# First routed feed-forward: its tile loop takes the 128-row tiles in pairs

## The chip, the cores and the metric

One core of a Trainium2 chip runs one program. The metric is device time in microseconds (us) for one execution, lower is better; of several executions the median is taken. TensorE (PE), VectorE (DVE), ScalarE (ACT), GpSimd (POOL) and SyncE (SP) each run their own instruction stream and meet through semaphores. PEld is TensorE's loading of a stationary operand, which can lie beside a running matmul. SP and POOL issue the transfers (DMAs) of the part that matters here.

## What is computed

The reference is a perceiver block of six residual steps on x of 64 x 32 x 256 numbers (2048 rows of 256, all float32). The third one is the step of this study, a feed-forward with 32 experts of which each row uses one:

```python
logits = x_flat @ router_w.T + router_b
routed_idx = jnp.argmax(logits, axis=-1)
def expert_mlp(w1, b1, w2, b2):
    h = jax.nn.relu(x_flat @ w1 + b1)
    return jax.nn.relu(h @ w2 + b2)
y_all = jax.vmap(expert_mlp)(weights1, bias1, weights2, bias2)
out_flat = y_all[routed_idx, jnp.arange(n)]
```

w1 is 256 x 64 and w2 is 64 x 256 for each expert. x_flat is the layer-normalised x, and out_flat is added to x.

## The kernel before, in words

The program runs its steps one after another, with a barrier of all engines between them: two small attentions, the first feed-forward (`routed_ffn0`), a cross attention over a context of 64 x 257 rows, one more small attention, and a second feed-forward (`routed_ffn1`).

`routed_ffn0` has two parts. In the first, the router, every row gets an expert and a slot in a table `x_slots0` in HBM, in which the rows of one expert stand together and each expert's share is padded to whole tiles of 128 rows. The table is first filled with zeros by one DMA, and then the 2048 rows (with a row number as 257th value) are scattered into it by 16 indirect DMAs of POOL (L932). There are `TILES0` tiles, the most that 2048 rows and 32 experts can need: 47. E32 holds the expert of each tile.

The second part is the tile loop, from L935 on. Each tile goes through these steps, with the names used later:

- **SP** (L961 to L975): wait until the tile that used the same buffers 8 tiles ago has been projected (`s_y`), read the tile's expert number into a register (L968), issue the load of that expert's weights `WB` (L969, 192.5 KB), then the load of the tile's 128 rows `XS` (L973, 128.5 KB). There are NB = 8 buffers of each.
- **PE** `turn(t)` (L987): two 128 x 128 transposes of the rows into PSUM, `pX`.
- **DVE** `rows_across` (L1019): copies pX to SBUF, `XT`; then `pad_row` (L1024) and `row_known` (L1031) work out the row of the output to which each slot belongs (padding slots get rows of their own).
- **PE** `hidden(t)` (L996): the first product into `pH`, 64 partitions x 128. A float32 matmul is two instructions in the trace, so this is 4 instructions of 128 columns.
- **ACT** (L1049): relu with bias from pH into `HT`.
- **PE** `out(t)` (L1003): the second product into `pY`, 2 instructions of 256 columns, with 65 rows (64 hidden values and a row of ones for the bias).
- **ACT** (L1056): relu from pY into `Y`.
- **POOL** (L1063): an indirect DMA that scatters Y's 128 rows into `y_rows0` in HBM.

PE's order is written out: in round t it does turn(t), hidden(t-1), out(t-2). pX, XT, pH, HT and pY are double-buffered. After the loop SP waits for all scatters (L975), loads the rows back in 4 DMAs (L978), and DVE adds them to x (L1041).

Of the kernel before, what the change touches and what calls it, by code (L numbers as in the profile page):

```python
# [24 lines left out]
P = 128  # L25
# [683 lines left out]
TILES0 = (TOK + NE0 * (P - 1)) // P  # L709
# [3 lines left out]
def routed_ffn0(nc, tag, X, g, dram):  # L713
# [5 lines left out]
    with ExitStack() as ctx:  # L719
# [8 lines left out]
        HT = [sb(f"hidden_t{i}", [H0 + 1, P]) for i in range(2)]  # L728
# [3 lines left out]
        with ExitStack() as ctx2:  # L732
# [38 lines left out]
            with nc.Block() as block:  # L771
# [48 lines left out]
                def _(dve):  # L820
# [35 lines left out]
                    for i in range(2):  # L856
                        nc.vector.memset(HT[i][H0:H0 + 1, :], 1.0)
# [78 lines left out]
        with ExitStack() as ctx3:  # L936
            a3 = Scope(nc, ctx3, tag + "e")
            NB = 8
            XS = [a3.sb(f"xs{i}", [P, XE]) for i in range(NB)]
            WB = [a3.sb(f"w_expert{i}", [P, FW]) for i in range(NB)]  # L940
            XT = [a3.sb(f"xt{i}", [P, KT, P]) for i in range(2)]
            Y = [a3.sb(f"y{i}", [P, D]) for i in range(NB)]
            ID = [a3.sb(f"row{i}", [P, 1], U32) for i in range(NB)]
            PR = [a3.sb(f"pad_row{i}", [P, 1]) for i in range(2)]
            YR = a3.sb("y_rows", [P, TILES, D])
            s_xs = [a3.sem(f"slots_loaded{i}") for i in range(NB)]
            s_wb = [a3.sem(f"expert_loaded{i}") for i in range(NB)]
            s_ys = [a3.sem(f"y_scattered{i}") for i in range(NB)]
# [3 lines left out]
            pX = [a3.ps(f"pX{i}", [P, KT, P]) for i in range(2)]  # L952
            pH = [a3.ps(f"pH{i}", [H0, P]) for i in range(2)]
            pY = [a3.ps(f"pY{i}", [P, D]) for i in range(2)]
            N = TILES0

            def uses(t):

                return 16 * (t // NB + 1)

            with nc.Block() as block:  # L961
                @block.sync
                def _(sp):
                    for t in range(N):
                        i = t % NB
                        if t >= NB:
                            sp.wait_ge(s_y, t - NB + 1)
                        e = sp.value_load(E32[0:1, t:t + 1], min_val=0, max_val=NE0 - 1)  # L968
                        sp.dma_start(WB[i][:, :], dram["ffn0_w"][bass.ds(e, 1)].rearrange("a p n -> p (a n)")  # L969
                                     ).then_inc(s_wb[i], 16)  # L970
                        if t >= NB:
                            sp.wait_ge(s_id, t - NB + 1)
                        sp.dma_start(XS[i][:, :], xs[t * P:(t + 1) * P, :]).then_inc(s_xs[i], 16)  # L973
                    for i in range(NB):
                        sp.wait_ge(s_ys[i], 16 * len(range(i, N, NB)))  # L975
# [6 lines left out]
                def _(pe):  # L982
                    def turn(t):
                        pe.wait_ge(s_xs[t % NB], uses(t))
                        wait(pe, s_te, t - 1)
                        for k in range(KT):
                            mm = nc.tensor.transpose(pX[t % 2][:, k, :], XS[t % NB][:, k * P:(k + 1) * P],  # L987
                                                     g["ident"][:, :])
                        mm.then_inc(s_t, 1)

                    def hidden(t):
                        pe.wait_ge(s_wb[t % NB], uses(t))
                        pe.wait_ge(s_te, t + 1)
                        wait(pe, s_hr, t - 1)
                        for k in range(KT):
                            mm = nc.tensor.matmul(pH[t % 2][:, :], WB[t % NB][:, k * H0:(k + 1) * H0],  # L996
                                                  XT[t % 2][:, k, :], start=(k == 0), stop=(k == KT - 1))
                        mm.then_inc(s_h, 1)

                    def out(t):  # L1000
                        pe.wait_ge(s_hr, t + 1)
# [4 lines left out]
                    for t in range(N + 2):  # L1006
                        if t < N:
                            turn(t)
                        if 0 <= t - 1 < N:
                            hidden(t - 1)  # L1010
# [1123 lines left out]
```

## Time and profile before

| | us |
|---|---|
| median of 3 runs | 1969.39 |
| the runs | 1963.25, 1969.39, 1969.78 |
| the profiled execution | 1963.34 |
| its span in the trace | 1961.6 |
| the tile loop in it, first SP issue to the first load back | 351.4 to 482.5 |

The profiled execution is close to the lowest of the three runs and 6 us below their median. Its own time is 1.7 us above its span. A busy time is the sum of an engine's instructions in a stretch; "PEclk" is the clock that TensorE was granted as a share of 2.4 GHz, so 0.50 is 1.2 GHz. "Idle before ... <-" names what an engine waited for. Records of PE matmuls run until their result is out, so that a matmul's record overlaps the next one's by some 0.2 us, and the spacing of their starts is the rate.

### The profile page before, as it was taken

Reading aid. Unit: us, or ns where it says so; the run is one execution under the profiler, and the core shown is the slowest. Engines: PE = TensorE matmul, PEld = TensorE weight load, DVE = VectorE, ACT = ScalarE, POOL = GpSimd, SP = SyncE. Lnnn points to the kernel's source line nnn. Section 1 sums busy time; section 2 is a strip of 40 time slices with the busy share of each in tenths; the row PEclk is TensorE's granted clock in tenths of the full one; section 3 lists DMA queues with packets and bytes.
Section 4 is the critical chain, followed back from the end, with each engine's and each line's share of the span. In section 5 each row is a group of like instructions: output and inputs, shape, how many; then the busy total and the mean of one; then the engine's idle time right before and its main releaser. Section 6 shows DMA issues by size and latency. Waiting matters only on the chain. (4 is left out here: it accounts for less than half of the span.)

```text
span 1961.6 us, 39082 instructions
## 1 busy us (share of the span) xinstructions
PE 1629.3 (83%) x13714; PEld 1195.6 (61%) x13715; DVE 940.4 (48%) x2638; ACT 713.1 (36%) x1607; POOL 608.0 (31%) x584
## 2 busy tenths in 40 slices
PE   6788743797489999999999999776507999999997
PEld 4555533464387878788787878454404555566554
DVE  3577644222376757667575766267311222222222
ACT  4243311222365656566665656332101111111111
POOL 3355422233142515243342513244260111111111
PEclk9798865555699999999999999887558999999999
DMA  4000032554420313121121311100893111111111
GB/s 134 14 3 3 3 89 75 176 173 147 131 81 28 95 32 88 38 69 54 54 72 35 89 32 55 28 3 2 264 401 109 24 22 22 22 22 24 22 22 14
DMA packets 120211, 135.72 MB, mean 69 GB/s; under 512 B 18500, under 2 KB 113476, under 8 KB 118052
## 3 DMA queue, kind: packets, MB, share of 16 engines
q1 hardware_dynamic: 108884, 115.50, 19.5%
q0 software_dynamic: 10176, 17.65, 3.9%
q8 instruction: 75, 1.23, 0.3%
q10 hardware_dynamic: 1040, 1.05, 0.2%
q14 instruction: 36, 0.29, 0.0%
HBM read 102.92 MB, written 31.24 MB: 68 GB/s over the span
## 5 line engine op out<-in xcount | busy, mean ns | idle before, releaser
L1194 PE MATMUL L1x_pS<-L1x_ctx_t_parts,L1x_queries_to_context 128*128 128x258 f32 x1536 | 209.9, 287 | 1.0 <-DVE L1x_queries_to_context L1372 1.0
L1194 PE MATMUL L1x_pM<-L1x_qt_parts,L1x_ctx_parts 128*128 128x512 f32 x768 | 196.9, 405 | 11.6 <-DVE L1x_qt_parts L1421 10.0
L1544 POOL TENSOR_TENSOR L1x_ctx_t_parts<-L1x_ctx_t,L1x_ctx_t_parts 128x514 fp32r<-128x514 f32 x64 | 83.3, 1301 | 395.1 <-ACT L1x_ctx_t_parts L1497 395.0
L1194 PEld LDWEIGHTS L1x_pS<-L1x_ctx_t_parts,L1x_queries_to_context 128*128 128x128 f32 x1536 | 196.7, 191 | 5.7 <-issue 1.2
L1976 POOL DMA_INDIRECT out<-L1fe_y,L1fe_rows x39 | 60.7, 1558 | 423.3 <-DVE L1fe_y L2024 412.5
L1194 PEld LDWEIGHTS L1x_pM<-L1x_qt_parts,L1x_ctx_parts 128*128 128x128 f32 x768 | 140.7, 189 | 51.9 <-DVE L1x_qt_parts L1421 15.4
L1958 ACT ACTIVATE all_x<-L1fe_pG 128x512 f32<-128x512 f32 x78 | 46.6, 597 | 333.3 <-PE L1fe_pG L1906 333.3
L1511 ACT ACTIVATE L1x_probs<-L1x_pS,L1x_neg_max 128x257 f32<-128x257 f32 x256 | 121.5, 475 | 105.3 <-DVE L1x_neg_max L1414 101.4
L1929 PE MATMUL L1fe_pY<-L1f_w_experts,all_x 128*128 x624 | 144.9, 385 | 9.3 <-ACT all_x L1966 9.2
L1906 PE MATMUL L1fe_pG<-L1f_w_experts,all_x 128*128 x312 | 148.6, 599 | 1.2 <-DVE all_x L1986 1.2
L1906 PE MATMUL L1fe_pU<-L1f_w_experts,all_x 128*128 x312 | 147.4, 595 | 0.0
L1929 PEld LDWEIGHTS L1fe_pY<-L1f_w_experts,all_x 128*128 128x128 f32 x624 | 115.3, 190 | 32.5 <-issue 18.4
L2017 DVE COPY all_x<-L1fe_pH 128x512 f32<-128x512 f32 x39 | 27.0, 692 | 225.0 <-PE L1fe_pH L1916 225.0
L1421 DVE TENSOR_TENSOR L1x_qt_parts<-L1x_pA,L1x_qt_parts 128x512 fp32r<-128x512 f32 x128 | 87.2, 686 | 72.7 <-ACT L1x_qt_parts L1469 72.7
L1414 DVE TENSOR_REDUCE L1x_neg_max<-L1x_pS 128x1 f32<-128x257 f32 x256 | 106.1, 418 | 20.9 <-PE L1x_pS L1194 20.8
L1906 PEld LDWEIGHTS L1fe_pU<-L1f_w_experts,all_x 128*128 128x128 f32 x312 | 56.7, 191 | 78.6 <-issue 78.5
L651 POOL TENSOR_TENSOR L_s<-L_s,L_mx 128x512 f32<-128x512 f32 x48 | 53.1, 1123 | 159.6 <-DVE L_mx L524 159.1
L1431 DVE TENSOR_SCALAR L1x_probs<-L1x_probs,L1x_recips 128x257 f32<-128x257 f32 x256 | 95.5, 416 | 4.6
L1906 PEld LDWEIGHTS L1fe_pG<-L1f_w_experts,all_x 128*128 128x128 f32 x312 | 59.6, 192 | 60.3 <-issue 58.4
L1535 POOL TENSOR_TENSOR L1x_ctx_parts<-L1x_ctx,L1x_ctx_parts 128x512 fp32r<-128x512 f32 x64 | 82.0, 1281 | 46.0 <-ACT L1x_ctx_parts L1503 46.0
L1372 DVE SCALAR_TENSOR_TENSOR L1x_queries_to_context<-L1x_pS,L1x_queries_to_context 128x256 fp32r<-128x256 f32 x160 | 57.1, 417 | 64.6 <-ACT L1x_queries_to_context L1458 63.7
L1258 PE MATMUL L1x_pA<-all_ident,L1x_probs 128*128 128x128 f32 x512 | 70.3, 275 | 18.5 <-DVE L1x_probs L1431 18.5
(242 smaller groups left out, 3040.7 us busy)
## 6 DMA issues: line engine op xcount, KB each, us to landing
L1x_ctx_t<-in_ctxT SPq DMA_DIRECT2D x64, 257.0 KB, 2.7
L1x_ctx<-in_ctx SPq DMA_DIRECT2D x64, 256.0 KB, 2.7
L1f_w_experts<-in_ffn_gu SPq DMA_DIRECT2D x8, 2048.0 KB
L0fe_w_expert<-in_ffn_w SPq DMA_DIRECT2D x47, 192.5 KB, 2.4
L1x_ctx_last_rows<-in_ctx_last SPq DMA_DIRECT2D x64, 128.0 KB, 3.1
L1f_w_experts<-in_ffn_d SPq DMA_DIRECT2D x8, 1024.0 KB
x_slots<-L0fr_zeros SPq DMA_DIRECT2D x1, 6039.5 KB, 24.7
L0fe_xs<-x_slots SPq DMA_DIRECT2D x47, 128.5 KB, 2.5
```

The source lines that it names most:

```text
L1194: mm = nc.tensor.matmul(out, lhs(x), rhs(y), start=(first and n == 0), stop=(last and n == len(PARTS) - 1))
L1258: mm = nc.tensor.transpose(pA[k][:, t * P:(t + 1) * P], PRv[:, i, t, k * P:(k + 1) * P], g["ident"][:, :])
L1372: ins = nc.vector.scalar_tensor_tensor(out=Gr[:, 1, m, :, h * L:(h + 1) * L], in0=src, scalar=XD ** -0.5, in1=Gr[:, 0, m, :, h * L:(h + 1) ...
L1414: nc.vector.tensor_reduce(NM[:, i, t:t + 1], pS[t][:, 0:SK], AX.X, ALU.max, negate=True).then_inc(s_nm, 1)
L1421: nc.vector.tensor_tensor(PTr[:, 1, k, :], pA[k][:, :], PTr[:, 0, k, :].bitcast(F32), ALU.subtract).then_inc(s_plo, 1)
L1431: nc.vector.tensor_scalar(PRv[:, i, t, :], PRv[:, i, t, :], RC[:, i, t:t + 1], None, ALU.mult).then_inc(s_p, 1)
L1511: nc.scalar.activation(PRv[:, i, t, :], pS[t][:, 0:SK], ACT.Exp, bias=NM[:, i, t:t + 1], accum_out=SM[:, i, t:t + 1]).then_inc(s_e, 1)
L1535: nc.gpsimd.tensor_tensor(CXr[:, i, 1], CX[:, i, :, :], CXr[:, i, 0].bitcast(F32), ALU.subtract).then_inc(s_cxl, 1)
L1544: nc.gpsimd.tensor_tensor(CTr[:, i, 1, :, 0:SK], CT[:, :, :], CTr[:, i, 0, :, 0:SK].bitcast(F32), ALU.subtract).then_inc(s_ctl, 1)
L1906: mm = nc.tensor.matmul(bank[n][:, :], XST[:, i, k, :], W[:, bass.ds(e * WE + (k * 2 * F1 + off + n * 512), 512)], start=(k == 0), stop=(k ...
L1929: mm = nc.tensor.matmul(pY[:, :], HT[:, f, :], W[:, bass.ds(e * WE + (GU + f * D), D)], start=(f == 0), stop=(f == FT1 - 1))
L1976: pool.indirect_dma_start(out, bass.IndirectOffsetOnAxis(ap=ID[:, t:t + 1], axis=0), Y[:, t % 2, :], None, bounds_check=P + TOK - 1, oob_i ...
```

## The change

The loop of the second part takes two tiles, a pair u, in each round. There are N = TILES0 // 2 rounds, and TILES0 is rounded up to an even number, 48. Buffers for rows are now 4 of double size (PB = 4), weights still 8 single ones. Every step's wait and semaphore counts pairs. SP waits once per pair, reads and issues the first tile's weights, then the second tile's, and then one load with both tiles' rows (257 KB). PE does four transposes, eight hidden instructions and four out instructions per round; the wait for the second tile's weights stands inside `hidden`. The copy to XT is one of 512 elements, pad_rows and rows_known are one instruction each for two tiles, ACT evicts pH in two instructions (two biases) and pY in one of 512. POOL still issues one scatter per tile. PE's order is the same in pairs: turn(u), hidden(u-1), out(u-2).

```diff
-TILES0 = (TOK + NE0 * (P - 1)) // P
+TILES0 = -(-(TOK + NE0 * (P - 1)) // (2 * P)) * 2
...
-                    for t in range(N):
-                        i = t % NB
-                        if t >= NB:
-                            sp.wait_ge(s_y, t - NB + 1)
-                        e = sp.value_load(E32[0:1, t:t + 1], min_val=0, max_val=NE0 - 1)
-                        sp.dma_start(WB[i][:, :], dram["ffn0_w"][bass.ds(e, 1)].rearrange("a p n -> p (a n)")
-                                     ).then_inc(s_wb[i], 16)
-                        if t >= NB:
-                            sp.wait_ge(s_id, t - NB + 1)
-                        sp.dma_start(XS[i][:, :], xs[t * P:(t + 1) * P, :]).then_inc(s_xs[i], 16)
+                    for u in range(N):
+                        if u >= PB:
+                            sp.wait_ge(s_y, u - PB + 1)
+                        for t in (2 * u, 2 * u + 1):
+                            e = sp.value_load(E32[0:1, t:t + 1], min_val=0, max_val=NE0 - 1)
+                            sp.dma_start(WB[t % NB][:, :], dram["ffn0_w"][bass.ds(e, 1)].rearrange("a p n -> p (a n)")
+                                         ).then_inc(s_wb[t % NB], 16)
+                        if u >= PB:
+                            sp.wait_ge(s_id, u - PB + 1)
+                        sp.dma_start(XS[u % PB][:, :, :], xs[2 * u * P:(2 * u + 2) * P, :].rearrange("(j p) d -> p j d", p=P)
+                                     ).then_inc(s_xs[u % PB], 16)
...
+                    def hidden(u):
+                        pe.wait_ge(s_te, u + 1)
+                        wait(pe, s_hr, u - 1)
+                        for j in range(2):
+                            w = WB[(2 * u + j) % NB]
+                            pe.wait_ge(s_wb[(2 * u + j) % NB], 16 * uses(u))
+                            for k in range(KT):
+                                mm = nc.tensor.matmul(pH[u % 2][:, j, :], w[:, k * H0:(k + 1) * H0],
+                                                      XT[u % 2][:, j, k, :], start=(k == 0), stop=(k == KT - 1))
                         mm.then_inc(s_h, 1)
...
+                    for u in range(N + 2):
+                        if u < N:
+                            turn(u)
+                        if 0 <= u - 1 < N:
+                            hidden(u - 1)
+                        if u >= 2:
+                            out(u - 2)
...
+                    for t in range(TILES0):
+                        u, j = t // 2, t % 2
+                        if j == 0:
+                            pool.wait_ge(s_ye, u + 1)
+                            pool.wait_ge(s_id, u + 1)
+                        pool.indirect_dma_start(ys, bass.IndirectOffsetOnAxis(ap=ID[u % PB][:, j:j + 1], axis=0),
+                                                Y[u % PB][:, j, :], None).then_inc(s_ys[u % PB], 16)
```

## Rows read from the trace of the kernel before

**Rows 1.** Busy time by stretch: us, PE, PEld, DVE, ACT, POOL, PEclk, DMA share, GB/s.
```profile
70.00:80.00 10.00, 10.00 (x123) 6.69 (x124) 9.27 (x27) 7.73 (x14) 8.18 (x10) 1.00 0.05 14
...
370.00:460.00 90.00, 90.00 (x275) 57.50 (x275) 23.96 (x102) 25.49 (x69) 32.47 (x34) 0.50 0.59 178
```

**Rows 2.** Timeline of a steady round of the loop: start us, us, engine, line.
```profile
401.15 1.22 PE L1003 MATMUL L0fe_pY<-L0fe_w_expert,L0f_hidden_t 65*128 65x256 f32 x2
402.17 0.63 PE L987 MATMUL L0fe_pX<-all_ident,L0fe_xs 128*128 128x128 f32 x2
402.73 1.12 PE L996 MATMUL L0fe_pH<-L0fe_xt,L0fe_w_expert 128*64 128x128 f32 x4
403.11 0.34 SPq L969 DMA_DIRECT2D L0fe_w_expert<-in_ffn_w  x1
403.49 0.43 SPq L973 DMA_DIRECT2D L0fe_xs<-x_slots  x1
403.78 1.22 PE L1003 MATMUL L0fe_pY<-L0fe_w_expert,L0f_hidden_t 65*128 65x256 f32 x2
```

**Rows 3.** Timeline of the loop's end, PE, ACT, POOL and SP.
```profile
476.81 2.08 PE L1003 MATMUL L0fe_pY<-L0fe_w_expert,L0f_hidden_t 65*128 65x256 f32 x4
...
478.73 0.95 POOL L1063 DMA_INDIRECT y_rows<-L0fe_y,L0fe_row  x1 [1.25 <-ACT L0fe_y L1056]
478.93 0.38 ACT L1056 ACTIVATE L0fe_y<-L0fe_pY 128x256 f32<-128x256 f32 x1 [0.47 <-PE L0fe_pY L1003]
479.99 0.96 POOL L1063 DMA_INDIRECT y_rows<-L0fe_y,L0fe_row  x1 [0.30 <-issue]
482.53 0.93 SPq L978 DMA_DIRECT2D L0fe_y_rows<-y_rows  x2
```

**Rows 4.** Groups by line within 352 to 482: busy, mean ns of one, idle before.
```profile
L996 PEld LDWEIGHTS L0fe_pH<-L0fe_xt,L0fe_w_expert 128*64 128x64 f32 x188 | 33.6, 218 | 15.9 <-issue 15.9
L1003 PEld LDWEIGHTS L0fe_pY<-L0fe_w_expert,L0f_hidden_t 65*128 65x128 f32 x94 | 23.8, 313 | 15.4 <-issue 15.2
L1019 DVE COPY L0fe_xt<-L0fe_pX 128x256 f32<-128x256 f32 x47 | 20.0, 425 | 111.1 <-PE L0fe_pX L987 111.1
L1056 ACT ACTIVATE L0fe_y<-L0fe_pY 128x256 f32<-128x256 f32 x47 | 18.0, 383 | 36.7 <-PE L0fe_pY L1003 36.7
L1049 ACT ACTIVATE L0f_hidden_t<-L0fe_pH,L0fe_w_expert 64x128 f32<-64x128 f32 x47 | 17.0, 362 | 99.9 <-PE L0fe_pH L996 99.9
```

**Rows 5.** Groups of the last stage, evictions of 512 elements from PSUM, same columns.
```profile
L1958 ACT ACTIVATE all_x<-L1fe_pG 128x512 f32<-128x512 f32 x78 | 46.6, 597 | 333.3 <-PE L1fe_pG L1906 333.3
L2017 DVE COPY all_x<-L1fe_pH 128x512 f32<-128x512 f32 x39 | 27.0, 692 | 225.0 <-PE L1fe_pH L1916 225.0
```

**Rows 6.** Timeline of SP's first loads and PE's first transposes.
```profile
351.41 0.37 SPq L969 DMA_DIRECT2D L0fe_w_expert<-in_ffn_w  x1
351.83 0.43 SPq L973 DMA_DIRECT2D L0fe_xs<-x_slots  x1
353.04 0.35 SPq L969 DMA_DIRECT2D L0fe_w_expert<-in_ffn_w  x1
...
354.14 0.69 PE L987 MATMUL L0fe_pX<-all_ident,L0fe_xs 128*128 128x128 f32 x2 [35.70 <-DMA L0fe_xs<-x_slots]
...
358.24 0.34 SPq L969 DMA_DIRECT2D L0fe_w_expert<-in_ffn_w  x1
358.62 0.43 SPq L973 DMA_DIRECT2D L0fe_xs<-x_slots  x1
359.79 0.34 SPq L969 DMA_DIRECT2D L0fe_w_expert<-in_ffn_w  x1
```

**Rows 7.** Row loads' time from issue to landing: whole loop, then median within 361 to 371.
```profile
DMA to landing us min/median/max: 2.3/2.5/4.7
...
L0fe_xs<-x_slots SPq DMA_DIRECT2D x6, 128.5 KB, 3.2
```

**Rows 8.** The same within 452 to 457; then loads of 257 KB in cross attention.
```profile
L0fe_xs<-x_slots SPq DMA_DIRECT2D x2, 128.5 KB, 4.2
...
L1x_ctx_t<-in_ctxT SPq DMA_DIRECT2D x63, 257.0 KB, 2.7
```

**Rows 9.** The last scatters' time to landing, within 478 to 493.
```profile
y_rows<-L0fe_y,L0fe_row POOLq DMA_INDIRECT x2, 2.4
```

**Rows 10.** Router: the last DVE steps that grow with TILES0, and POOL's release.
```profile
325.00 1.66 DVE L893 TENSOR_TENSOR L0fr_tile_past<-L0fr_tile_no,L0fr_first_tile 1x1457 f32<-1x1457 f32 x1
326.69 1.66 DVE L896 TENSOR_REDUCE L0fr_tile_expert_f<-L0fr_tile_past 1x47 f32<-1x1457 f32 x1
...
POOL x_slots L932 <- DVE L0f_slots L891: 28.2, 1, 28.2
```

**Rows 11.** SP's waits within 352 to 482: us in total, times, longest.
```profile
SPq L968 <- PE L0fe_pY L1003: 35.9, 35, 1.1
```

More of the change, by code:

```diff
@@ L1000, in out, with turn @@
[L1000 to L1012 removed]
+                    def turn(u):
+                        pe.wait_ge(s_xs[u % PB], 16 * uses(u))
+                        wait(pe, s_te, u - 1)
+                        for j in range(2):
+                            for k in range(KT):
+                                mm = nc.tensor.transpose(pX[u % 2][:, j, k, :], XS[u % PB][:, j, k * P:(k + 1) * P],
+                                                         g["ident"][:, :])
+                        mm.then_inc(s_t, 1)
@@ new lines, in out @@
+                    def out(u):
+                        pe.wait_ge(s_hr, u + 1)
+                        wait(pe, s_ye, u - 1)
+                        for j in range(2):
+                            mm = nc.tensor.matmul(pY[u % 2][:, j, :], HT[u % 2][:, j, :],
+                                                  WB[(2 * u + j) % NB][0:H0 + 1, KT * H0:KT * H0 + D],
+                                                  start=True, stop=True)
+                        mm.then_inc(s_y, 1)
+                    for u in range(N + 2):
[5 more added lines that the diff above has]
+                            out(u - 2)
@@ new lines, in pad_rows, with rows_known @@
+                    def pad_rows(u):
+                        wait(dve, s_id, u - 1)
+                        nc.vector.scalar_tensor_tensor(out=PR[u % 2][:, :], in0=XS[u % PB][:, :, D], scalar=0.0,
+                                                       in1=PAD[:, 2 * u:2 * u + 2], op0=ALU.is_equal, op1=ALU.mult
+                                                       ).then_inc(s_pr, 1)
+                    def rows_known(u):
+                        dve.wait_ge(s_pr, u + 1)
+                        if u >= PB:
+                            dve.wait_ge(s_ys[u % PB], 32 * uses(u - PB))
+                        nc.vector.tensor_tensor(ID[u % PB][:, :], PR[u % 2][:, :], XS[u % PB][:, :, D], ALU.add
@@ L1032, in row_known @@
                                                 ).then_inc(s_id, 1)
-                    for t in range(N):
-                        rows_across(t)
-                        pad_row(t)
-                        row_known(t)
+                    for u in range(N):
+                        rows_across(u)
+                        pad_rows(u)
+                        rows_known(u)
                     for c in range(PASSES):
```

104 lines of the change are left out of this document (38 added, 66 removed).

## The prediction

> **What bounds the loop now.** I read first the busy time by stretch: in the loop's steady part PE is busy 90.00 us of 90, DVE, ACT and POOL at most 36%, and the granted clock is 0.50, the 1.2 GHz level [rows 1]. So the loop goes at PE's pace, and its length counts in full, because barriers stand on both sides. The timeline gives that pace: groups of out, turn and hidden start at 401.15, 402.17, 402.73 and the next out at 403.78 [rows 2], so a tile takes 1.02 + 0.56 + 1.05 = 2.63 us. Not all of it is matmul. At the loop's end two outs follow each other in one group of four instructions that lasts 2.08 us, against 1.22 for two [rows 2, 3]: two more instructions of 256 columns cost 0.86. An out is thus 0.86, a turn (two of 128 columns) 0.43, a hidden (four of 128) 0.86: 2.15 us a tile. The other 0.48 is lost at the three changes of group: 1.02 - 0.86 = 0.16 in out, 0.56 - 0.43 = 0.13 ahead of hidden, 1.05 - 0.86 = 0.19 ahead of out. The groups by line agree: ahead of hidden and out the weight load stood idle 15.9 and 15.4 us, for nothing that the profile shows [rows 4].
>
> Beside PE there is the return of a buffer. SP fills buffers 8 tiles deep: in most rounds it waits about 1 us for an out (35 waits, 35.9 us) [rows 11] and then loads for a tile whose turn comes five rounds, 13 us, later. A row load lands in 2.5 us, at worst 4.7 [rows 7]; it is hidden by a wide margin.
>
> **Part by part.**
>
> PE, group changes: halved per tile, since a round still has three. A round of a pair is P0 = 2 x 2.15 + 0.48 = 4.78 us instead of 5.26. The wait for the second weights inside hidden I cost at nothing: turn's weight load carries a wait too and no time shows ahead of it beyond out's own 0.16 [rows 2]; if it cost another change it would be 0.13 to 0.19 a round.
>
> The 48th tile, so that there are 24 whole pairs: 47 x 2.63 = 123.6 before, 24 x 4.78 = 114.7 after: 8.9 less if PE never waits.
>
> Evictions: two DVE copies of 0.43 become one of 0.69, two ACT evictions of 0.38 one of 0.60 [rows 4, 5]. In a round of 4.78 ACT then has 2 x 0.36 + 0.60 = 1.3, DVE about 1.1, POOL 2 x (0.95 + 0.30) = 2.5 [rows 3]. All stay under PE, so this gains nothing in the steady rounds. pad_rows and rows_known lie on DVE behind the copy, hidden as well.
>
> Router: 31 more elements in two DVE steps of 1.66 us, some 0.03 each, run while POOL scatters and SP waits for that [rows 10]; the zero fill grows by a 47th long before POOL's first scatter, which DVE releases. Nothing.
>
> Return of a buffer, the step that turns: with four pair buffers SP may load pair u when out(u-4) is done, at the end of round u-2. turn(u) opens round u. Only round u-1, 4.78 us, lies between, where 13 us lay before. What has to fit in: out's end is known 0.20 after the next group starts (401.15 + 1.22 against 402.17), SP needs 0.74 to its first issue (402.37 to 403.11), 0.34 for it, 0.75 for the next register read (358.62 + 0.43 to 359.79), 0.34, and 0.04 to the row load, now the last of the three (the spacing 403.11, 0.34, 403.49) [rows 2, 6]. That is 2.41; with 0.04 from landing to PE it is 2.45 plus the landing. The landing of the 257 KB load isn't in this trace in that place. Low bound 2.5, the median of the half-sized one; a 257 KB load elsewhere takes 2.7; 3.2 is what row loads took while SP ran ahead without waiting; high bound 4.2 to 4.7, where they were late [rows 7, 8]. I take 3.0, between 2.7 and 3.2, because 642 KB now go out within 1.5 us of each other and two scatters lie beside them. R = 5.45 us then, over P0: PE will wait for rows.
>
> The price: round u ends at turn(u) + P0, and turn(u) starts R after the end of round u-2. So two rounds take P0 + R = 10.23 us, 5.11 each, 2.56 a tile, and most of the gain per tile has gone.
>
> Start: SP issues weights at 351.41, second weights 351.78 + 0.78, rows at about 352.95, landing 2.7 later: turn(0) at 355.7 instead of 354.14 [rows 6]. A pair of issues takes SP 2.6 us, so turn(1) is at 358.35 and turn(2) follows turn(1) and hidden(0): 358.35 + 0.86 + 0.13 + 1.72 + 0.19 = 361.25. turn(3) = 366.0. Twenty rounds on, turn(23) = 366.0 + 10 x 10.23 = 468.3. Round 23 ends at 473.1, the two without a turn add 3.75 and 1.72, and 0.20 to out's signal: 478.8, where it was 478.89 [rows 3].
>
> End: ACT 0.04 later and for 0.60, 0.28 to POOL, which now has two scatters to issue, 0.95 + 0.30 apart, and 2.4 to landing [rows 3, 9]: 478.8 + 4.6 = 483.4, against 479.99 + 2.4 = 482.4. So +1.0.
>
> Late landings: row loads were late around 382 and 453, and nobody waited. Now each is in R. A median of 4.2 instead of 2.5 over two loads [rows 8], and a second spell like it: +2, between 0 and 5.
>
> Sum: +3 us on the profiled 1963.3 is 1966.3, on the median 1969.4 it is 1972.4. The runs of before span those 6 us, so I give 1970 and count differences against the median.
>
> **What two rules of the skill say.** Row loads took 2.3 us and more however little else ran [rows 7]. The Trainium skill, "DMA: Bandwidth & Descriptors", section "Rules for kernel authors", advises both to coalesce small transfers and to issue a DMA early and wait on it late. By the first the change pays, by the second it costs, as it gives up most of the rounds between issue and use; the trace lets me price only the second, since no one waits for the number of transfers. By the skill alone the sum would be the -6 of the case without waits.
>
> **Rivals.**
>
> PE never waits for rows. If landing stays at or under 2.3, R is within P0. turn(23) = 366.0 + 20 x 4.78 = 461.6, the loop ends 6.7 earlier than in my sum of +1.0, so -5.7. For it: 2.3 does occur; against: it belongs to a load of half the size with one weight load ahead. At landing 2.5 it would be -4.
>
> Slower, by the row load queued behind two weight loads and two scatters: each us of landing costs ten, once every two rounds. Landing at 4.2 gives 1.0 + 12 + 2 = +15, at 4.7 +20, so 1984 to 1989. It decides from a landing of about 3.7, where the total reaches +10. For it: 3.2 already while SP issued 321 KB every 1.56 us, against 642 KB within 1.5 us now [rows 6, 7]; against: steady rounds reach only 0.59 of the DMA engines [rows 1].
>
> The change doesn't do what it says: the 0.48 stays per tile, because it belongs to the matmuls' weights and not to the group. P0 = 5.26 and two rounds 10.71: +4.8 on my sum, about +8, still within 0.5%.
>
> The clock rises. PE at 1.2 GHz for all of 120 us though it is busy throughout; elsewhere 10.00 of 10 at 1.00 [rows 1]. Were the pairs to bring 2.4 GHz, P0 = 2.15 + 0.48 = 2.63, two rounds 8.08, ten of them 21.5 less, some 2 more at both ends: -21, 1948. Against: being busy without a break evidently isn't enough here, and the pairs change no matmul's shape. The Trainium skill, "TensorE: Matmul & The Clock Gate", section "Why this matters for your kernels", says that TensorE kept busy continuously reaches full clock, by which this rival would be likely; the trace of the loop does not agree.
>
> **Chances.** My forecast (rows awaited, landing 2.5 to 3.7, -4 to +10, the third rival within it) 0.68; PE never waits 0.15; slower through the landing 0.13; clock 0.04. A measurement of this kernel can tell about 0.5% from no change, 9.8 us. Faster 0.04, same 0.83, slower 0.13. The range leaves out the clock and the worse half of the slow case: from -6 on a run near 1967 to +13: 1961 to 1982.
>
> **What would show it.** Right, the trace shows turn waiting for the row load in most rounds from the fifth pair on, by 0.3 to 1 us; rounds alternating or averaging about 5.1 us; row loads issued 2.4 us after the turn that follows their out and landing in about 3.0; group changes of 0.13 to 0.19 three times a round; PEclk 0.50; the first transposes at 355.7, and loads back issued at about 483.5 to 486. Wrong, it shows no such wait and rounds of 4.8, or landings of 4 and more, or a PEclk above 0.50 in the loop. A wait of PE for copies or ACT would break the sum altogether.

## The result and the profile after

| | before | after |
|---|---|---|
| median, beside each other on one chip | 1966.07 (5 runs) | 1980.75 (1974.76 to 1982.76, 5 runs) |
| ratio after / before, 95% interval | | 1.0062 [1.0038, 1.0085] |
| the same, measured again beside experiments | 1963.85 (19 runs) | 1971.14 (1968.13 to 1978.45, 6 runs), 1.0034 [1.0021, 1.0047] |
| span of the profiled execution | 1961.6 | 1978.7, and 1976.4 the second time |
| loop, first weight issue to first load back | 131.1 | 132.2, and 136.3 the second time |

The change costs a third to two thirds of a per cent. 1980.75 lies inside the range given, 1961 to 1982, near its upper end; the likeliest case had been "no change", and the first measurement is slower by 0.62%. Part of that is luck: the prediction counted from a median of 1969.39, and beside the changed kernel the kernel before had 1966.07, so the difference is 14.7 us where the range ended at +13. In the second measurement it is 7.3. The loop had been forecast at 134.1 us and came out at 132.2 and 136.3. That looks like a hit, but the terms below it are not those of the sum, and most of the program's extra time does not lie in the loop at all.

**PE waits for rows.** Waits of the loop (us in total, times, longest us), of PE alone from 372 us on, and the landing of the row loads:

```profile
PE L0fe_pX L990 <- DMA L0fe_xs<-x_slots: 63.3, 16, 37.5
PEld L0fe_pX L990 <- DMA L0fe_xs<-x_slots: 72.7, 19, 37.8
...
PE L0fe_pX L990 <- DMA L0fe_xs<-x_slots: 23.2, 13, 3.6
...
DMA to landing us min/median/max: 2.8/3.7/5.1
```

The first wait, 37.5 us, is the idle time before the loop, as before [rows 6]. Without it and the first rounds' waits, 23.2 us in 13 waits are left, where the loop before had PE busy without a break [rows 1]. The landing is at the bottom: 3.7 us in the median for the load of 257 KB, 2.5 for the half-sized one before [rows 7].

**One round at the old clock.** Timeline of PE and SP (start, duration, engine, line):

```profile
378.27 1.11 PE L990 MATMUL L0fe_pX<-all_ident,L0fe_xs 128*128 128x128 f32 x4 [3.63 <-DMA L0fe_xs<-x_slots]
...
381.21 2.08 PE L1009 MATMUL L0fe_pY<-L0fe_w_expert,L0f_hidden_t 65*128 65x256 f32 x4
383.08 1.06 PE L990 MATMUL L0fe_pX<-all_ident,L0fe_xs 128*128 128x128 f32 x4
384.02 1.44 SPq L970 DMA_DIRECT2D L0fe_w_expert<-in_ffn_w  x2
384.07 1.97 PE L1001 MATMUL L0fe_pH<-L0fe_xt,L0fe_w_expert 128*64 128x128 f32 x8
385.50 0.43 SPq L974 DMA_DIRECT2D L0fe_xs<-x_slots  x1
385.96 2.08 PE L1009 MATMUL L0fe_pY<-L0fe_w_expert,L0f_hidden_t 65*128 65x256 f32 x4
388.87 1.11 PE L990 MATMUL L0fe_pX<-all_ident,L0fe_xs 128*128 128x128 f32 x4 [0.82 <-DMA L0fe_xs<-x_slots]
```

A round without a wait is 383.08 - 378.27 = 4.81 us, against two rounds of 2.63 before [rows 2]. The buffer's return can be read off: out ends at 381.21 + 2.08 = 383.29, SP issues weights 0.73 later, the rows at 385.50, and PE goes on at 388.87, after a landing of 3.3. The prediction counts R from the start of the next group, here 383.08, so R = 5.79 us. Two rounds, 378.27 to 388.87, took 10.60, which is P0 + R.

**But the clock moved.** Busy time by stretch (columns as in [rows 1]), with nearly the whole loop in the last line:

```profile
370.00:377.00 7.00, 4.64 (x28) 3.52 (x27) 1.70 (x6) 2.42 (x6) 3.06 (x4) 0.98 0.42 118
385.00:397.00 12.00, 10.95 (x37) 7.55 (x35) 1.99 (x7) 2.42 (x6) 4.93 (x6) 0.50 0.64 180
425.00:431.00 6.00, 3.05 (x19) 2.15 (x17) 0.92 (x3) 1.81 (x4) 3.65 (x4) 1.00 0.57 165
360.00:480.00 120.00, 92.19 (x369) 67.01 (x369) 22.10 (x72) 26.68 (x67) 40.05 (x42) 0.69 0.61 175
```

It goes back and forth between 0.50 and 1.00; the mean is 0.69, while the loop before stayed at 0.50 throughout [rows 1]. At 1.00 a group of turns takes about 0.5 us, hidden 1.0 and out 1.1, and PE then simply waits longer for rows:

```profile
425.37 0.60 PE L990 MATMUL L0fe_pX<-all_ident,L0fe_xs 128*128 128x128 f32 x4
425.90 1.09 PE L1001 MATMUL L0fe_pH<-L0fe_xt,L0fe_w_expert 128*64 128x128 f32 x8
426.92 1.13 PE L1009 MATMUL L0fe_pY<-L0fe_w_expert,L0f_hidden_t 65*128 65x256 f32 x4
431.18 0.33 PE L990 MATMUL L0fe_pX<-all_ident,L0fe_xs 128*128 128x128 f32 x1 [3.14 <-DMA L0fe_xs<-x_slots]
```

**The loop's end.** With the last rounds at 1.00, PE is done at 481.01 + 1.99 = 483.0 and POOL is late: its last scatters follow each other at its own 1.27 us.

```profile
477.33 0.66 PE L990 MATMUL L0fe_pX<-all_ident,L0fe_xs 128*128 128x128 f32 x4 [0.26 <-DMA L0fe_xs<-x_slots]
...
481.01 1.99 PE L1009 MATMUL L0fe_pY<-L0fe_w_expert,L0f_hidden_t 65*128 65x256 f32 x8
...
484.76 0.96 POOL L1075 DMA_INDIRECT y_rows<-L0fe_y,L0fe_row  x1 [0.30 <-issue]
486.03 0.96 POOL L1075 DMA_INDIRECT y_rows<-L0fe_y,L0fe_row  x1 [0.30 <-issue]
487.30 0.96 POOL L1075 DMA_INDIRECT y_rows<-L0fe_y,L0fe_row  x1 [0.30 <-issue]
489.78 1.48 SPq L980 DMA_DIRECT2D L0fe_y_rows<-y_rows  x3
```

**Outside the loop.** The profiled span grew by 17.1 us. 6.2 of it lie ahead of the loop's first issue (351.4 to 357.6), and 5.9 of these already ahead of this feed-forward's own first load (275.00 before, 280.87 after), in code that the change doesn't touch and that runs before it. The other profiles below have the loop's first issue anywhere from 350.5 to 357.5, the kernel before with deeper buffers at 356.0, so nothing ties these 6.2 us to the change. 1.1 lies in the loop. 6.2 lies in the cross attention, from its first to its last matmul into L1x_pM, 687.5 before and 693.7 after, and this comes back in the second profile of the changed kernel (693.1). The third attention adds 3.5, the last stage and the seams the small rest.

The cross attention has no changed line. What differs is the queue that brings code. Packets and MB of it within 667 to 1147 us, the kernel before first, then after:

```profile
q14 instruction: 1, 0.01, 0.0%
...
q14 instruction: 26, 0.21, 0.1%
```

That is about five in each of the middle passes of a loop over the context. And where a pass begins, ACT is late. Its last instruction of one pass and the first of the next, before and after:

```profile
692.99 0.61 ACT L1503 CAST L1x_ctx_parts<-L1x_ctx 128x512 fp32r<-128x512 f32 x1
693.50 1.57 ACT L1449 ACTIVATE L1x_qt_parts<-L1x_pS,L1x_bq 128x256 fp32r<-128x256 f32 x4
```

```profile
698.62 0.61 ACT L1515 CAST L1x_ctx_parts<-L1x_ctx 128x512 fp32r<-128x512 f32 x1
701.07 1.57 ACT L1461 ACTIVATE L1x_qt_parts<-L1x_pS,L1x_bq 128x256 fp32r<-128x256 f32 x4 [1.84 <-PE L1x_pA L1230]
```

0.51 us from the one start to the next before, 2.45 after. PE then waits for DVE's part of the same tensor, a wait that the kernel before doesn't have (within 667 to 1147 us: in total, times, longest):

```profile
PE L1x_pS L1230 <- DVE L1x_qt_parts L1373: 3.6, 5, 0.8
```

The profile names PE for ACT's 1.84 us, as the last thing that it can see; that the instruction itself had not arrived is an inference from the packets. By a count over the two programs, waits that stand by themselves included, the paired loop has 64 fewer ACT instructions than the loop before (119 against 183), so all later code of ACT stands that much earlier; this was the first thing to test.

### The profile page after: what moved, and what is told of

It is laid out like the page before. It is cut to its first block and busy times, and to the rows that moved or that the text cites. A ratio compares the mean times of both kernels' runs of the same rounds, so it can differ in the third digit from the quotient of the medians.

```text
span 1978.7 us, 38813 instructions
## 1 busy us (share of the span) xinstructions
PE 1609.6 (81%) x13722; PEld 1190.7 (60%) x13723; DVE 929.2 (47%) x2569; ACT 706.6 (36%) x1585; POOL 609.1 (31%) x585
## 3 DMA queue, kind: packets, MB, share of 16 engines
q10 hardware_dynamic: 1040, 1.05, 0.2%
```

## The experiments

All ratios are to the kernel before on the same chip in the same job: 1963.85 us for the first four, 1966.98 for the next four, 1964.44 for e9 to e11, 1963.22 for e12. "Loop" is always from the first weight issue to the first load back; e6 and e11 issue a row load 1.4 us ahead of that, which it leaves out. Loop, PEclk and cross attention are read from the one profiled execution, the time is a median, and the two need not go together: e1's profiled execution, 1978.45 us, was the slowest of its six, 7.3 above their median, and e4's, 1928.43, the slowest of its five, 5.8 above.

| | time, us | ratio | loop | PEclk in the steady part | cross attention |
|---|---|---|---|---|---|
| e1 changed kernel again | 1971.14 | 1.0034 [1.0021, 1.0047] | 136.3 | 0.50 and 1.00 | 693.1 |
| e2 with 64 more on ACT | 1963.8 | 1.0003 [0.9991, 1.0015] | 132.4 | 0.50 and 1.00 | 686.0 |
| e3 before, 64 more on ACT | 1971.07 | 1.0035 [1.0023, 1.0047] | 131.1 | 0.50 | 694.2 |
| e4 16 buffers | 1922.65 | 0.9785 [0.9772, 0.9798] | 83.6 | 1.00 | 694.6 |
| e5 before, 16 buffers | 1967.82 | 1.0002 [0.9988, 1.0017] | 131.3 | 0.50 | 685.9 |
| e6 rows first | 1946.48 | 0.9887 [0.9861, 0.9913] | 101.8 | 0.84 | 693.4 |
| e7 e4, PE one by one | 1935.24 | 0.9825 [0.9801, 0.9850] | 86.2 | 1.00 | 693.8 |
| e8 e4 and 68 on ACT | 1924.2 | 0.9781 [0.9764, 0.9798] | 84.4 | 1.00 | 686.9 |
| e9 e5 with a warm start | see below | | 116.1 | 1.00, then 0.50 | 688.7 |
| e10 e4, narrow evictions | 1939.93 | 0.9859 [0.9830, 0.9889] | 84.7 | 1.00 | 705.9 |
| e11 e8, rows first | 1918.29 | 0.9764 [0.9743, 0.9784] | 80.8 | 1.00 | 687.0 |
| e12 changed, PE one by one | 1988.27 | 1.0123 [1.0106, 1.0139] | 147.5 | 0.50 | 693.9 |

### The code behind the loop: e1, e2, e3

e1 is the changed kernel. e2 puts the 64 instructions back as copies of one element that nobody reads; e3 adds the same number to the kernel before, two per tile. The lines that e2 adds:

```diff
                             nc.scalar.activation(Y[v % PB][:, :, :], pY[v % 2][:, :, :], ACT.Relu).then_inc(s_ye, 1)
+                            for n in range(3 * v, min(3 * v + 3, 64)):
+                                nc.scalar.copy(FILL[:, n:n + 1], g["eps"][:, 0:1])
```

> The changed kernel once more, unaltered, for a second profile and as the base of the other runs. Theory A (most of the +14 us of the first profiles lies outside the tile loop: code fetches of ACT in the cross attention's loop, some 1 us in each of five passes, and phases of TensorE's clock): the tile loop, first weight load issued to first load back issued, again takes 132 us (before 131.1), turn waits for rows in most rounds, the cross attention from its first to its last context product takes 693.7 against 687.5. Rival B (the tile loop itself carries the loss): the loop is 8 us or more longer than before's 131. Total 1.006 of before by both.

> The changed kernel with 64 one-element copies added to ACT inside the tile loop, where ACT is idle most of the time; ACT's instructions after the loop stand again where they stood in the kernel before (the pairing had taken 64 of its 183 instructions away). Theory A: no code fetches in the middle passes of the cross attention, its context products take 687.5 again, total about 5 us under the changed kernel, the tile loop unchanged within 1 us. Rival B (those 6 us are chance or come from where the tables lie in HBM): the cross attention stays at 693 to 694 and the total stays within 2 us of the changed kernel.

> The kernel before with the same 64 one-element copies on ACT in its tile loop, so that ACT's later instructions move by as many places as the pairing moved them the other way (half of 128). The loop's rounds have idle time of ACT for them. Theory A: the cross attention's middle passes now fetch code and take 1 us more each, 693 instead of 687.5, total +5 us; the tile loop stays at 131. Rival B (fetching isn't the cause): total and cross attention as before.

Code packets within 667 to 1147 us, e2 first, then e3:

```profile
q14 instruction: 2, 0.02, 0.0%
...
q14 instruction: 26, 0.21, 0.1%
```

It works in both directions. With its 64 places filled, the changed kernel has no fetches in the middle passes, its cross attention takes 686.0 us and the whole is at 1.0003 [0.9991, 1.0015], the time of the kernel before. With 64 added, the kernel before, its loop unchanged at 131.1 us, gets the 26 packets, 694.2 us, and 1.0035. By the medians, then, this effect is as large as the loss that e1 measures, 0.34%: adding it costs 7.2 us (e3), removing it gives 7.3 back (e2). That nothing else adds to the loss is not shown, since the profiles of e1 and e2 differ by 15.9 us, of which the cross attention has 7.1, the loop 3.9 and the third attention 2.0. The first measurement's loss was 0.62%, and its further 0.28% has no experiment of its own, though the two intervals overlap. Which part of a pass's code is dropped and fetched again, and why this offset is the bad one, no run here tells.

### Depth and order of the loads: e4, e6

```diff
-            NB = 8
+            NB = 16
```

> The changed kernel with 8 pair buffers for rows and outputs and 16 for weights instead of 4 and 8, so that a load is issued as many tiles ahead as before. Theory of the prediction (a pair's load is on the path, R against P0): no waits of turn for rows after the first rounds, rounds of 4.78 us at the clock of 1.2 GHz and less where 2.4 GHz is granted, landings of 4 us without consequence; the tile loop takes 122 to 126 us instead of 132. Rival (the DMA engines can't carry more, or SP's issue sets the pace at 2.6 us a pair): waits for rows stay and the loop takes 130 or more. A second question is the clock: if turn's waits were what kept it at 1.2 GHz, more than a third of the loop is now at 2.4 GHz and it takes 100 to 115 us.

Busy time of e4 within 376 to 428, the landing of its row loads, and the starts of two rounds:

```profile
376.00:428.00 52.00, 48.71 (x297) 36.51 (x296) 16.63 (x54) 22.41 (x56) 34.96 (x37) 1.00 0.91 304
...
DMA to landing us min/median/max: 2.8/4.5/6.0
...
392.81 0.65 PE L990 MATMUL L0fe_pX<-all_ident,L0fe_xs 128*128 128x128 f32 x4
395.37 0.60 PE L990 MATMUL L0fe_pX<-all_ident,L0fe_xs 128*128 128x128 f32 x4
```

The loads land later than ever, 4.5 us, and hardly matter: within 366 to 430 us PE waits for rows 3.8 us in all. PE stays at 1.00 and a round takes 2.5 to 2.6 us when nothing stops it. The loop is shorter by 47 us than before and the time by 2.15%. It is also shorter than the 100 to 115 us expected for a clock that rises, and most of the gain is the clock: without waits at 0.50 the loop had been expected at 122 to 126 us. What is left is still mostly PE's own work: from turn(3) at 367.00 to turn(23) at 423.67 a round takes 2.83 us in the mean, of which 2.5 are PE's. Beside it little is free: the DMA engines have a share of 0.91 at 304 GB/s, against 0.59 and 178 before [rows 1], and POOL's two scatters of 1.27 us per pair nearly fill the round.

e6 keeps 8 buffers and moves SP's row load ahead of the two weight loads:

```diff
                         if u >= PB:
                             sp.wait_ge(s_y, u - PB + 1)
+                        if u >= PB:
+                            sp.wait_ge(s_id, u - PB + 1)
+                        sp.dma_start(XS[u % PB][:, :, :], ...).then_inc(s_xs[u % PB], 16)
                         for t in (2 * u, 2 * u + 1):
...
-                        if u >= PB:
-                            sp.wait_ge(s_id, u - PB + 1)
-                        sp.dma_start(XS[u % PB][:, :, :], ...).then_inc(s_xs[u % PB], 16)
```

> The changed kernel with each pair's row load issued ahead of its two weight loads. Theory (the row load lands late because it stands third in the queue, 3.7 us after its issue, and PE's transposes wait for it): it lands 2.5 to 3 us after its issue and about 1.5 us sooner after the buffer comes free, the waits for rows fall from 16 to 19 of 24 rounds to under 8, the clock is at 1.00 in more of the loop, and the loop takes 85 to 115 us instead of 132 to 136; ratio 0.980 to 0.997. Rival (the buffer's return through SP, not the place in the queue, is what counts, and with four pairs of buffers the weights now land late instead): the waits move from the transposes to the hidden matmuls, which run three rounds' work later and so should stand it; if they don't, the loop stays at 125 to 136 us and the ratio at 0.998 to 1.005.

Its steady part, the landing of the row loads, and PE's wait for them within 375 to 450:

```profile
376.00:440.00 64.00, 55.69 (x281) 41.17 (x279) 16.27 (x53) 20.63 (x52) 32.20 (x34) 0.84 0.81 245
...
DMA to landing us min/median/max: 2.6/3.7/5.1
...
PE L0fe_pX L990 <- DMA L0fe_xs<-x_slots: 12.1, 11, 2.4
```

The size is within what the theory gave, 101.8 us and 0.9887, but its reason was half wrong. The row load does not land sooner after its own issue when it is the first of three, still 3.7 us in the median; it is only issued earlier by what the two weight issues take, 1.5 us (384.02 to 385.50 in the round above). With that PE's waiting is about halved, 12.1 us against 23.2, and the clock is up for longer. So the place in the queue, to which the prediction's slow case and the expectation had put the late landing down, is not seen in it. It is not ruled out either, as e6's DMA engines are busier, 0.81 against 0.61; with 16 buffers, where the shares are closer (0.93 and 0.96), the landing is 4.6 us behind the weights (e8) and 4.4 ahead of them (e11).

### What raises the clock: e5, e7, e9, e12

Is it the depth by itself? e5 is the kernel before with NB = 16.

> The kernel before with 16 buffers instead of 8, tile by tile as it was. Theory (the time that the deep paired version took out of the loop came from TensorE's work in pairs, and the depth only let it through): the old loop is bound by PE's own 2.63 us per tile at a granted clock of 0.50, a wait of 0.03 us stands before its transposes, so deeper buffers have nothing to give: loop from the first weight load to the first load back 131 +- 2 us, clock 0.50 throughout, ratio 0.999 to 1.001. Rival (the depth alone does it: 8 buffers make small stops on PE, and without them the clock rises in the old loop too): loop 84 to 95 us with the clock at 1.00 in most of it, ratio 0.975 to 0.982.

```profile
370.00:480.00 110.00, 110.00 (x337) 70.14 (x336) 29.61 (x126) 31.29 (x84) 40.10 (x42) 0.50 0.57 169
```

No: busy 110.00 of 110 us, at 0.50, 131.3 us. Without the pairs, and with the start that this loop has by itself, the depth is worth nothing. The Trainium skill, "TensorE: Matmul & The Clock Gate", section "Why this matters for your kernels", would have TensorE at full clock when it is kept busy; this stretch does not agree.

Is it the grouping of PE's work? e7 keeps e4's depth, loads, pair waits and wide evictions, and lets PE go through a pair's tiles one by one:

```diff
-                    for u in range(N + 2):
-                        if u < N:
-                            turn(u)
-                        if 0 <= u - 1 < N:
-                            hidden(u - 1)
-                        if u >= 2:
-                            out(u - 2)
+                    for u in range(N + 2):
+                        steps = []
...
+                        for half in range(2):
+                            for s in steps:
+                                next(s, None)
```

> The deep paired version (16 buffers) with its waits, loads and evictions as they are, but PE goes through each pair's two tiles one by one: four transposes, four hidden matmuls, one output matmul, and again, so three changes of group per tile as in the kernel before. Theory (fewer changes of group per tile keep PE fuller and raise its clock): the clock stays at 0.50 for most of the loop and the loop takes 115 to 131 us, ratio 0.995 to 1.001. Rival (half the waits alone do it, and the grouping of PE's work gives only its 0.24 us per tile): the clock is at 1.00 in the steady part as in the deep version, the loop takes 84 to 95 us, ratio 0.978 to 0.984.

```profile
376.00:434.00 58.00, 57.56 (x317) 38.55 (x316) 18.40 (x60) 24.23 (x60) 37.76 (x40) 1.00 0.90 291
```

The theory falls, and so it seems the grouping with it: 1.00 throughout, loop 86.2 us. The profile is of one of four executions: three took 1931.41 to 1935.83 us at a mean clock of 0.891 to 0.893, and the fourth 1961.18 at 0.879. The fourth counts in the median of the table and not in the ratio, and it was not profiled; that its loop lost the clock, as e9's below, is likely but not shown. But this kernel differs from e5 at its start too: its first rounds are transposes and hidden matmuls without an out among them, and the clock rose there. So e9 gives e5 such a start, 32 matmuls of 128 columns in a row ahead of the loop:

```diff
+                    for n in range(32):
+                        nc.tensor.matmul(pX[n % 2][:, n % KT, :], g["ident"][:, :], g["ident"][:, :], start=True, stop=True)
                     for t in range(N + 2):
```

> The tile-by-tile loop with 16 buffers, and ahead of it 32 matmuls of 128 by 128 by 128 on TensorE back to back, whose results nobody reads, while the first rows are on their way. Without them this loop ran 131.3 us at 0.50. Theory (the level of the clock in this loop depends on how TensorE's work starts, since in the paired versions the first rounds are long runs of transposes and hidden matmuls without an output matmul between them; once up it stays up if nothing stops it): the clock goes to 1.00 during the extra matmuls, the loop then runs at about 1.4 us per tile as the ungrouped paired one did and takes 86 to 95 us with up to 5 us of delay at its start, ratio 0.978 to 0.985. Rival (half the waits per tile are what keeps the clock up): it falls back to 0.50 within the first rounds and stays there, the loop takes 131 to 138 us, ratio 1.000 to 1.004.

```profile
395.22 0.70 PE L1003 MATMUL L0fe_pY<-L0fe_w_expert,L0f_hidden_t 65*128 65x256 f32 x2
398.65 0.69 PE L987 MATMUL L0fe_pX<-all_ident,L0fe_xs 128*128 128x128 f32 x2 [2.73 <-DMA L0fe_xs<-x_slots]
...
360.00:390.00 30.00, 28.05 (x167) 19.44 (x166) 12.60 (x54) 12.31 (x33) 14.37 (x15) 1.00 0.84 252
400.00:460.00 60.00, 60.00 (x184) 38.21 (x183) 15.90 (x68) 17.17 (x46) 21.16 (x23) 0.50 0.57 168
```

Both expectations were half right. The tile-by-tile loop, at 0.50 from end to end in e5, runs at 1.00 once it has been started so, at 1.43 us a tile. Then PE waits 2.73 us for rows, the clock falls, and in the 60 us that follow, busy without a break, it does not come back. The executions of this kernel took 1921.51, 1950.86, 1951.72 and 1956.67 us, the first with a mean clock of 0.902 and the others of 0.880 to 0.882; only the last was profiled, so for the first a loop that never fell is likely but not shown. For such a spread no ratio is given. Whether the kernel before with its 8 buffers would hold 1.00 after such a start was not tried.

The changed kernel did come back, again and again. e12 asks whether this is the grouping: the changed kernel with its 8 buffers and e7's order of PE.

> The changed kernel (8 buffers, pair waits, wide evictions) with only TensorE's order undone: it goes through a pair's two tiles one by one, three changes of group per tile. Open is why the clock rose nine times inside the paired loop and not once inside a tile-by-tile loop that had started at 0.50. Theory (the grouping of TensorE's work raises it: in a loop at 0.50 one by one, rounds of 2 times 2.62 us are as before): the clock is up at most near the start, where rounds hold no output matmul, and stays at 0.50 for the rest; two rounds take 5.24 plus a return of 2.45 and a landing of 3.7 us, 11.4, and the loop 134 to 142 us against 132 to 136 of the changed kernel, ratio 1.004 to 1.010. Rival (pair waits alone do it): the clock is up in a third or more of the loop as in the changed kernel, the loop takes 130 to 137 us, ratio 1.002 to 1.006.

```profile
370.18 0.70 PE L1013 MATMUL L0fe_pY<-L0fe_w_expert,L0f_hidden_t 65*128 65x256 f32 x2
374.08 0.69 PE L990 MATMUL L0fe_pX<-all_ident,L0fe_xs 128*128 128x128 f32 x2 [3.20 <-DMA L0fe_xs<-x_slots]
...
385.38 0.69 PE L990 MATMUL L0fe_pX<-all_ident,L0fe_xs 128*128 128x128 f32 x2 [0.55 <-DMA L0fe_xs<-x_slots]
386.00 1.12 PE L1003 MATMUL L0fe_pH<-L0fe_xt,L0fe_w_expert 128*64 128x128 f32 x4
387.05 1.22 PE L1013 MATMUL L0fe_pY<-L0fe_w_expert,L0f_hidden_t 65*128 65x256 f32 x2
388.06 0.63 PE L990 MATMUL L0fe_pX<-all_ident,L0fe_xs 128*128 128x128 f32 x2
388.63 1.12 PE L1003 MATMUL L0fe_pH<-L0fe_xt,L0fe_w_expert 128*64 128x128 f32 x4
389.68 1.22 PE L1013 MATMUL L0fe_pY<-L0fe_w_expert,L0f_hidden_t 65*128 65x256 f32 x2
390.69 0.63 PE L990 MATMUL L0fe_pX<-all_ident,L0fe_xs 128*128 128x128 f32 x2
...
396.84 0.69 PE L990 MATMUL L0fe_pX<-all_ident,L0fe_xs 128*128 128x128 f32 x2 [0.70 <-DMA L0fe_xs<-x_slots]
...
376.00:480.00 104.00, 97.43 (x288) 57.61 (x288) 16.55 (x54) 21.84 (x54) 33.54 (x35) 0.50 0.53 154
```

Here the theory holds, for PE's order is all that differs from the changed kernel. The clock was up for 6.8 us in the first rounds, fell in a wait for rows of 3.20 us, and then stayed at 0.50 for the rest. Two rounds, 385.38 to 396.84, take 11.46 us where 11.4 had been worked out. The loop is 5 us longer than the upper end expected: twelve times 11.4 is 137, and what start and end take beyond their rounds had been put too low. Against e1 the grouping is worth 11 us of the loop in the profiles: about 6 for the changes of group, 0.48 us in every second round, and the rest for the clock. By the ratios it is worth more, 17 us, as e1's profiled execution was a slow one. Together: a suitable start brought the clock up in either order (e7, e9, e12), waits of 2.73 and 3.20 us took it away (e9, e12) where 1.15 (e9) and 1.2 (e4) had not, and only with PE's work in pairs was it seen to come back in mid-loop. Why the pairs do that and single tiles don't, with the same matmuls, is not settled.

### What else is in the 47 us: e8, e10, e11

e8 is e4 with 68 copies on ACT in the manner of e2.

> The deep paired version with 68 one-element copies on ScalarE spread over its rounds, so that the code behind the loop stands on ScalarE where it stood before. Theory (the extra code fetches of the cross attention cost 6 to 7 us and have to do with where ScalarE's instructions lie): cross attention back to 686 to 688 us from 694.6, fetches 36 to 40 packets in all, loop unchanged at 83 to 86 us, time about 1915 us, ratio 0.974 to 0.976. Rival (the fetches depend on the timing of the loop and not on the position): cross attention stays at 693 to 695 us, ratio 0.978 to 0.980.

The cross attention is back at 686.9 us, as the theory has it, and the code packets within 667 to 1147 us are 2. The ratio, though, is 0.9781 where e4 had 0.9785, which is the rival's range: the 8 us do not show in it. In its profile the loop began 5 us later than in e4's, in the part where starts vary from profile to profile; the two ran in different jobs, each against its own runs of the kernel before. e11 doesn't settle it: its loop is 2.8 us shorter than e4's and its cross attention 7.6, but by the ratios it is only 4 us faster. So in the deep kernels the repair shows in the stage and not in the time, and why is open.

e10 is e4 with two narrow copies on DVE and two narrow evictions of pY per pair.

```diff
-                            nc.scalar.activation(Y[v % PB][:, :, :], pY[v % 2][:, :, :], ACT.Relu).then_inc(s_ye, 1)
+                            for j in range(2):
+                                ins = nc.scalar.activation(Y[v % PB][:, j, :], pY[v % 2][:, j, :], ACT.Relu)
+                            ins.then_inc(s_ye, 1)
```

> The deep paired version with two narrow copies on VectorE and two narrow evictions of the output on ScalarE per pair in place of the wide ones; waits, loads and TensorE's order as they are. Theory (the wide evictions lie beside TensorE's and the queues' work): the loop takes 83 to 87 us as with wide ones (83.6 and 84.4), ratio 0.977 to 0.980. Rival (at the full clock a pair's round is 2.56 us and the two engines' turns come onto the path): the round grows by the 0.1 to 0.4 us that two narrow operations take more than a wide one, loop 86 to 92 us, ratio 0.980 to 0.983.

The loop takes 84.7 us, between e4's 83.6 and the rival's 86, and lies with the theory: the wide evictions bring at most 1 us. The ratio missed, 0.9859. Most of the miss lies again behind the loop: the cross attention takes 705.9 us instead of 694.6, in a kernel with 24 more instructions on ACT and on DVE than e4. A second offset, worse than the first, is the likely reading, but it isn't shown: within 667 to 1147 us e10 has 23 code packets, as many as e4, and both engines' code moved.

e11 puts the helpful edits together: 16 buffers, the row load first, 68 copies on ACT.

> The three edits that helped together: 16 buffers, the row load ahead of the weights, ScalarE's later code where it stood. Theory (with 16 buffers the loop is held by what the queues move, 304 GB/s at a share of 0.91, so the order of the loads has little left to give but the first tile's landing): loop 81 to 84.5 us, ratio 0.975 to 0.979. Rival (a transfer's place in the queue still decides, and the waits for rows that were left, 8 rounds, go): loop 76 to 80 us, ratio 0.972 to 0.975.

80.8 us for the loop and 0.9764 [0.9743, 0.9784], the best of this study. The loop is just under the theory's lower end, and within it at 82.2 us if the row load issued ahead is counted. It beats the kernel before by 46 us and the changed one by more.

## Why the prediction was right, and where it was not

Term by term, each from the loop's first weight issue on (forecast; profile of after; of e1):

| | forecast | after | e1 |
|---|---|---|---|
| to turn(3) | 14.6 | 14.4 | 15.8 |
| turn(3) to turn(23) | 102.3, and 2 for late landings | 105.3 | 106.7 |
| turn(23) to the end of the outs | 10.5 | 5.7 | 7.0 |
| from there to the first load back | 4.7 | 6.8 | 6.8 |
| sum | 134.1 | 132.2 | 136.3 |

- **P0 = 4.78: right.** 4.81 measured. That the 0.48 us belongs to the change of group, and not to the waits or the matmuls, is shown by e12: turn and out of a pair's second tile have no wait ahead of them there, and the groups still start 0.57, 1.05 and 1.01 us apart (388.06 to 390.69), as in the kernel before. The third rival is out.
- **The buffer's return is what PE waits for: right**, and so is the rule that two rounds take P0 + R: in the profile of after the rounds alternate, 4.5 us in the mean (4.1 to 5.2) and 6.0 (5.7 to 6.5). SP's part, 383.08 to 385.50, was 2.42 us where 2.41 had been worked out. The landing is the term that was mis-sized: 3.7 and 3.5 us in the median where 3.0 was taken, inside the bounds given. R was 6.0 in the mean instead of 5.45, 5 us over the ten, of which 2 had been allowed for as late landings. A landing of 3.7 is where the prediction let the slow case begin.
- **The clock stays at 0.50: wrong.** This rival had 0.04, and it came true in part, with a mean of 0.69. The argument against it, that pairs change no matmul's shape, is what failed: the level depended on the order of PE's work and on its start. It brought little here, 3 us over ten pairs of rounds (4.5 instead of 4.78) and 5 in the last rounds, and not the 21 of the rival. That sum already gave nothing for the rounds that lie inside R and took the others at 2.63 us; they took 4.1 to 5.2, since the clock was up above all where PE then waited.
- **The tail: 2 us short.** It was worked out for a PE that ends last; with the last rounds at 1.00, POOL with two scatters of 1.27 us per pair is late instead.
- **The evictions, the router and the 48th tile: as said**, at or near nothing (e10: at most 1 us in a much shorter loop; from the zero fill to the known slots 46.2 us against 46.1).
- **Outside the loop: not foreseen.** The prediction costed the edits where they stand and had no term for the code behind them. By e2 and e3 it is as large as the whole loss of e1: 6 to 7 us in the cross attention, with 26 instead of 1 code packets in its middle passes. With that term in the sum the forecast would have been 1976 to 1977, 0.4% over the median of before, and "slower by over 0.5%" should have had much more than 0.13. The third attention's 3.5 us had no term either, and no run here explains them.
- **The two rules of the skill.** What coalescing the loads is worth by itself no run isolates. To issue early and wait late, of which the sum had taken the price, is what e4 and e6 restore, with 47 and 29 us less in the loop than before, though the depth did this only together with the pairs (e5). The Trainium skill, "DMA: Bandwidth & Descriptors", section "Rules for kernel authors", names both; in this kernel the second was the one that counted, by e4 and e6.

So the forecast of the loop was right to 2 us partly by errors that cancelled, which is luck: return +3 over what was allowed, clock -3 and -5, tail +2. For the whole program the range held although the largest measured part of the loss was missing from the sum.

## What to carry to other kernels

Before work is put together in larger units, count the buffers in units: eight single buffers are four pairs, one round between a buffer's release and its use instead of five, and every microsecond of landing is then paid every second round. The same change with its depth restored was worth 2.2%, most of it through a clock that then stayed up, so measure a batching change at constant depth before judging it. When an edit changes how many instructions a loop has, compare the code queue and the times of the unchanged stages behind it, since 64 ACT instructions more or less cost or gave back 7 us there (e2, e3).

## What the runs showed of the hardware that was not expected

- The same tile loop, one tile at a time, ran at a granted clock of 0.50 for 131 us with PE busy 110.00 of 110 us (e5), and at 1.00, 1.43 instead of 2.63 us a tile, after 9 us of matmuls in a row (e9). That agrees with the Trainium skill, "TensorE: Matmul & The Clock Gate", section "Why this matters for your kernels", in its advice to warm TensorE up with matmuls. Waits for rows of 2.73 us (e9) and 3.20 us (e12) ended it for the rest of the loop, while the paired loop came back from a wait of 3.63 us (after).
- At 1.00 a change of group still costs: the groups of e9 and e7 are 1.43 us a tile apart, and 2.5 to 2.6 us a pair in e4, 0.15 less per tile for half the changes.
- A load of 257 KB landed 3.7 us after its issue in the median whether it was the first of three or the last (e6, after), and 4.5 us with the DMA engines at a share of 0.91 (e4).
- 64 one-element ACT instructions ahead of a stage decided between 1 or 2 and 26 code packets in its middle passes, and between 686 to 687.5 and 693 to 694 us for it (before, e1 to e3). In e10 the stage took 706 us with no more packets than e4.
